# Routing tokens to experts in groups, part of it inside the attention stages

## The edit

The list of experts becomes a region of 2048 rows for each expert in `zs` (8 and 15 regions and one tile), so a token's place needs only its expert and its rank, and no counts of other tiles' tokens ahead of it. The token tiles are routed in groups: in layer 0 tiles 0 to 11 and 12 to 13 inside `self0`, and 14 to 15 in `route` 0; in layer 1 tiles 0 to 11 inside `cross1`, and 12 to 15 in `route` 1. The fill covers all regions with 25 DMAs in three turns of `cross0`. The choice uses `max` and `max_index` per token tile. `moe` reads the row of each tile from a register, its loops on SP and DVE are unrolled. The second half of `w2` is loaded at the start of `self0`. The blocks end without GpSimd's drain.

```diff
-        m["zs0"] = scratch("zs0", [TILES0 * P, ZW0])
+        m["zs0"] = scratch("zs0", [E0 * B * S + P, ZW0])
         m["ys0"] = scratch("ys0", [4 * B * S, D])
-        m["zs1"] = scratch("zs1", [TILES1 * P, ZW])
+        m["zs1"] = scratch("zs1", [E1 * B * S + P, ZW])
         m["ys1"] = scratch("ys1", [4 * B * S, D])
...
+    fills = [(m["zs0"], ZW0, e) for e in range(E0 + 1)] + [(m["zs1"], ZW, e) for e in range(E1 + 1)]
+    m["fills"] = len(fills)
+
+    def fill_slots(pool, which):
+
+        for zs, width, e in which:
+            rows, k = (B * S, NT) if (zs.shape[0] - e * B * S) > P else (P, 1)
+            pool.dma_start(zs[e * B * S:e * B * S + rows, :].rearrange("(p t) d -> p t d", t=k),
+                           m["z"][:, 0:k, 0:width]).then_inc(m["zero_fill"], 16)
...
+            if isinstance(b, int) and b in (0, 1, 2):
+                fill_slots(pool, fills[b * 9:b * 9 + 9])
...
+def dve_best(dve, r, t0, t1):
+
+    n, top = t1 - t0, r["top"]
+    src = r["val"][:, 0:n, :] if r["which"] else r["lg"][:, t0:t1, :]
+    own_step(dve, r, *(dve.max(r["best"][:, i, :], src[:, i, :]) for i in range(n)))
+    own_step(dve, r, *(dve.max_index(r["at"][:, i, :], r["best"][:, i, :], src[:, i, :]) for i in range(n)))
+    own_step(dve, r, dve.tensor_copy(r["atf"][:, 0:n, :], r["at"][:, 0:n, 0:top]))
...
+def dve_choose(dve, r, m, t0, t1):
+
+    n, E, top = t1 - t0, r["E"], r["top"]
+    index = r["jx"][:, 0:E].unsqueeze(1).unsqueeze(1).to_broadcast([P, n, top, E])
...
+    oh, sel = (r[k][:, 0:n * top, :].rearrange("p (n k) e -> p n k e", k=top) for k in ("oh", "sel"))
+    own_step(dve, r, dve.tensor_tensor(oh, index, atf, ALU.is_equal))
+    own_step(dve, r, dve.tensor_reduce(r["ohb"][:, t0:t1, :], oh.rearrange("p n k e -> p n e k"), AX, ALU.max))
+    dve.nop().then_inc(r["oh_ready"], 1)
...
+def dve_place(dve, r, m, t0, t1, bank):
+
+    n, E, top = t1 - t0, r["E"], r["top"]
+    r["places"] += 1
+    dve.wait_ge(r["rank_ready"], r["places"])
+    pos = r["pos"][:, 0:n, :]
+    own_step(dve, r, dve.scalar_tensor_tensor(pos, r["jx"][:, 0:E].unsqueeze(1).to_broadcast([P, n, E]), float(B * S),
...
+def pe_ranks(pe, r, m, nth, t0, t1, bank):
+
+    n, E, ohb = t1 - t0, r["E"], r["ohb"]
+    v = bank[:, 0:n * E].rearrange("p (n e) -> p n e", n=n)
+    pe.wait_ge(r["oh_ready"], nth + 1)
+    ins = pe.matmul(v, m["upper"][:, :], ohb[:, t0:t1, :], start=True, stop=(t1 == 1))
+    for t in range(t1 - 1):
+        lo = max(t + 1 - t0, 0)
+        ins = pe.matmul(v[:, lo:n, :], m["ones"][:, :], ohb[:, t:t + 1, :].to_broadcast([P, n - lo, E]),
+                        start=False, stop=(t == t1 - 2))
...
+def pool_scatter(pool, r, m, nth, pairs):
+
+    width, zs = (ZW0, ZW)[r["which"]], m[f"zs{r['which']}"]
+    pool.wait_ge(r["slots_ready"], nth + 1)
+    for t, k in pairs:
+        r["scatters"] += 1
+        pool.indirect_dma_start(zs, bass.IndirectOffsetOnAxis(m["slots"][:, t, k:k + 1], 0), m["z"][:, t, 0:width], None)\
+            .then_inc(r["sent"], 16)
...
+            if isinstance(b, int) and b == B - 1 and s == 6:
+                ge(pe, f_act, 4 * B)
+                ge(pe, f_dve, 5 * B)
+                pe.wait_ge(m["const_in"], 32)
+                pe_ranks(pe, ro, m, 0, *GA, f_ps)
+            if isinstance(b, int) and b == B and s == 5:
...
+            if isinstance(b, int) and b == B - 1 and s == 1:
+                ge(dve, t_dve, 2 * (B - 2))
+                dve_best(dve, ro, *GA)
+            if isinstance(b, int) and b == B - 1 and s == 3:
+                dve_choose(dve, ro, m, *GA)
+            if isinstance(b, int) and b == B - 1 and s == 7:
+                dve_place(dve, ro, m, *GA, f_ps)
+            if isinstance(b, int) and b == B and s == 0:
+                ge(dve, t_dve, 2 * (B - 1))
+                dve_best(dve, ro, *GB)
+                dve_choose(dve, ro, m, *GB)
+            if isinstance(b, int) and b == B and s == 5:
+                dve_place(dve, ro, m, *GB, f_ps)
 
...
+            if isinstance(b, int) and b == B - 1 and s in (8, 10, 12, 14):
+                ge(pool, t_pool, 2 * (B - 2))
+                pool_scatter(pool, ro, m, 0, [(t, 0) for t in range(3 * (s - 8) // 2, 3 * (s - 8) // 2 + 3)])
+            if isinstance(b, int) and b == B and s == 12:
+                ge(pool, t_pool, 2 * (B - 1))
+                pool_scatter(pool, ro, m, 1, [(t, 0) for t in range(*GB)])
...
+            for e in range(E0):
...
+    last = (NT - 2, NT) if which == 0 else (NT - 4, NT)
+    nth = r["picks"]
...
+                for b in range(4):
+                    shared_h(pe, b)
+            pe_ranks(pe, r, m, nth, *last, ranks)
+            for t in range(NT):
+                ins = pe.matmul(counts[:, 0:E], m["ones"][:, :], r["ohb"][:, t, :], start=(t == 0), stop=(t == NT - 1))
+            ins.then_inc(r["rank_ready"], 1)
             if which == 1:
-                pe.wait_ge(slots_ready, 1)
+                for b in range(4, B):
+                    shared_h(pe, b)
+                pe.wait_ge(r["slots_ready"], nth + 1)
                 for j in range(4):
                     for t in range(4):
...
+            dve_best(dve, r, *last)
+            dve_choose(dve, r, m, *last)
+            dve_place(dve, r, m, *last, ranks)
+            dve.wait_ge(r["rank_ready"], r["places"] + 1)
+            own_step(dve, r, dve.tensor_tensor(cmp, counts[:, 0:E].unsqueeze(2).to_broadcast([P, E, NC]),
+                                               steps.unsqueeze(1).to_broadcast([P, E, NC]), ALU.is_gt))
...
+            own_step(dve, r, dve.tensor_scalar(padded, padded, -1.0, float(NT), ALU.mult, ALU.add))
+            own_step(dve, r, dve.tensor_tensor(own_cmp, own_cmp, padded.unsqueeze(1).to_broadcast([P, tiles, E]), ALU.mult))
+            own_step(dve, r, dve.tensor_reduce(row_f, own_cmp, AX, ALU.add))
+            own_step(dve, r, dve.tensor_tensor(row_f, row_f, jx, ALU.add))
+            own_step(dve, r, dve.tensor_scalar(row_f, row_f, float(E * NT), float(P), ALU.min, ALU.mult))
+            own_step(dve, r, dve.tensor_copy(m["row"][:, 0:tiles], row_f))
...
-            pool.wait_ge(m["zero_fill"], 16 * 6)
-            for k in range(top):
-                pool.wait_ge(slots_ready, k + 1)
-                for t in range(NT):
-                    pool.indirect_dma_start(zs, bass.IndirectOffsetOnAxis(m["slots"][:, k, t:t + 1], 0),
-                                            src[:, t, 0:width], None).then_inc(sent, 16)
-            pool.wait_ge(sent, 16 * NT * top)
+            pool_scatter(pool, r, m, nth, [(t, k) for t in range(*last) for k in range(top)])
+            pool.wait_ge(r["sent"], 16 * NT * top)
 
...
+        dve.tensor_tensor(m["to"][:, j:j + 1], zt[:, u, bass.ds(e + DEST, 1)], m["spill"][:, v:v + 1], ALU.min)\
+           .then_inc(meta_ready, 1)
+
+    def tile_rows(engine, j, n):
+
+        return list(nc.values_load_multi_w_load_instructions(m["row"][0:1, bass.ds(j, n)], engines=[engine],
+                                                             min_val=0, max_val=E * NT * P)[1])
+
+    def load(sp, row, u):
+        sp.dma_start(zt[:, u, :], zs[bass.ds(row, P), :]).then_inc(z_in[u], 16)
...
+            if isinstance(b, int) and b == B - 1:
+                ge(pe, kvq_act, 3 * B)
+                pe_ranks(pe, r, m, 0, *GA, kq_ps)
...
+            if isinstance(b, int) and b == B - 1:
+                ge(dve, ffn_dve, B - 2)
+                dve_probs(dve, r, *GA)
+                dve_best(dve, r, *GA)
+                dve_choose(dve, r, m, *GA)
...
+            if isinstance(b, int) and b == B - 1:
+                dve_place(dve, r, m, *GA, kq_ps)
...
             turns(pool, pool_turn)
+            pool.wait_ge(z_kept, B)
+            pool_scatter(pool, r, m, 0, [(t, k) for t in range(*GA) for k in range(TOP1)])
...
-    with nc.Block() as block:
+    with nc.Block(no_gpsimd_drain=True) as block:
```

More of the change, by code:

```diff
@@ L204, in build @@
         m["sem"] = sem
+        m["router"] = [router(m, which) for which in range(2)]
         cross0(nc, a, m)
@@ L541, in _ @@
             pool.memset(m["cw"], 1.0).then_inc(start, 1)
-            number_rows(pool, m, TOP1 * B * S).then_inc(start, 1)
-            pool.wait_ge(start, 6)
+            pool.memset(m["dest"], 1e6).then_inc(start, 1)
+            pool.iota(m["row"][:, 0:NT], [[1, NT]], base=0, channel_multiplier=NT).then_inc(start, 1)
+            pool.iota(m["row"][:, NT:NT + 2 * U], [[P, 2 * U]], base=TOP1 * B * S, channel_multiplier=1).then_inc(start, 1)
+            pool.wait_ge(start, 8)
+            pool.tensor_copy(m["tokens"][:, :], m["row"][:, 0:NT]).then_inc(start, 1)
+            pool.tensor_copy(m["spill"][:, :], m["row"][:, NT:NT + 2 * U]).then_inc(start, 1)
+            pool.wait_ge(start, 10)
             turns(pool, pool_turn)
+            pool.wait_ge(bo_added, B)
         @block.tensor
@@ L558, in _, with router @@
             turns(dve, dve_turn)
+def router(m, which):
+    E, top = (E0, 1) if which == 0 else (E1, TOP1)
```

(143 more changed lines are left out.)

72 lines of the change are left out of this document (32 added, 40 removed).

## What the kernel has to compute

```python
x = x + _L0_xattn_ref(_layernorm(x), ctx_768, ...)
...
x = x + _msa(_layernorm(x, ln1_w, ln1_b), w_qkv, w_proj)       # 16 heads
one_hot = jax.nn.one_hot(jnp.argmax(xf @ gate_w + gate_b, axis=-1), 8)
x = x + einsum('te,ted->td', one_hot, gelu(xf @ w1[e]) @ w2[e])  # HID 1024
...
x = x + _L1_xattn_ref(_layernorm(x), ctx_768, ...)
probs = softmax(xt @ router_W + router_b)                       # 15 experts
top_p, top_i = jax.lax.top_k(probs, 3)
x = x + relu(xt @ sW1 + sb1) @ sW2 + sb2 + sum_k top_p[k] * expert[top_i[k]](xt)
```

## Where the time went without the edit

| what | value |
|---|---|
| median of three runs | 1170.61 us |
| the profiled execution, and its span | 1167.28 us, 1165.5 us |
| busy share PE, DVE, ACT, POOL | 81%, 48%, 38%, 28% |
| 540 to 550 us (last turns of `self0`), busy in 10 us | PE 8.96, DVE 9.67, ACT 7.96, POOL 7.67 |
| 570 to 606 us, busy in 36 us | PE 2.55, DVE 6.01, POOL 15.52 |
| 895 to 984 us, busy in 89 us | PE 48.47, DVE 27.35, POOL 46.26 |
| the six fills of `zs` | issued 52.8 to 58.6 us, 11.5 to 32.6 us to landing |
| all DMA | 129.26 MB, of which HBM written 44.17 MB |

### Its profile

One profiled execution on the slowest core, in us unless ns is written; L12 is line 12 of the kernel. 1 busy time (PEld: TensorE's weight loads), 2 busy tenths in 40 slices (PEclk: granted clock), 3 DMA queues, 4 the chain that ended last, 5 costly groups with the idle time before them and its releaser, 6 DMA issues. The chain is left out here.

```text
span 1165.5 us, 23057 instructions
## 1 busy us (share of the span) xinstructions
PE 939.4 (81%) x7896; PEld 795.2 (68%) x7897; DVE 557.6 (48%) x1506; ACT 442.0 (38%) x994; POOL 330.6 (28%) x345
## 2 busy tenths in 40 slices
PE   7999999965888978889319999977997850999980
PEld 5677777753778868788219999976886630788860
DVE  2665655653777878778300000004565610455545
ACT  3544444422777766678001111113332200333320
POOL 2210000001354445545330111111110374344440
PEclk9999999986999878989559999998998975999995
DMA  6190000025332223321448555315330132344327
GB/s 217 49 366 30 8 7 0 1 74 166 96 84 80 66 63 96 92 73 30 156 165 293 181 185 181 117 38 179 105 103 1 51 117 102 111 127 126 121 90 288
DMA packets 76569, 129.26 MB, mean 111 GB/s; under 512 B 10096, under 2 KB 55552, under 8 KB 72256
## 3 DMA queue, kind: packets, MB, share of 16 engines
q1 hardware_dynamic: 63616, 91.05, 24.7%
q0 software_dynamic: 9968, 32.64, 7.6%
q10 hardware_dynamic: 2896, 4.35, 1.1%
HBM read 83.85 MB, written 44.17 MB: 110 GB/s over the span
## 5 line engine op out<-in xcount | busy, mean ns | idle before, releaser
L1358 POOL DMA_INDIRECT ys<-r_all,to x85 | 81.4, 957 | 254.5 <-DVE r_all L1329 160.4
L1288 PE MATMUL bank<-w_all,r_all 128*128 x616 | 147.0, 380 | 0.0
L740 ACT ACTIVATE r_all<-bank,r_all 128x256 f32<-128x256 f32 x256 | 108.8, 483 | 56.2 <-DVE r_all L791 54.7
L1288 PEld LDWEIGHTS bank<-w_all,r_all 128*128 128x128 f32 x616 | 110.6, 190 | 12.1 <-issue 0.3
L1295 ACT COPY r_all<-bank 128x256 f32<-128x256 f32 x85 | 31.8, 374 | 166.6 <-PE bank L1234 161.9
L638 PE MATMUL bank<-ident,r_all 128*128 128x128 f32 x512 | 90.8, 306 | 2.3 <-issue 1.7
L1234 PE MATMUL bank<-ident,r_all 128*128 128x128 f32 x170 | 34.2, 284 | 72.0 <-DMA r_all<-zs 40.2
L791 DVE TENSOR_REDUCE r_all<-bank 128x2 f32<-128x512 f32 x128 | 86.0, 680 | 12.9 <-PE bank L628 12.7
L1254 PE MATMUL bank<-r_all,w_all 128*128 128x128 f32 x736 | 88.3, 280 | 3.6 <-DMA w_all<-in_w 3.6
L1254 PEld LDWEIGHTS bank<-r_all,w_all 128*128 128x128 f32 x736 | 86.4, 196 | 4.0 <-issue 3.9
L797 POOL TENSOR_TENSOR r_all<-r_all 128x512 f16<-128x512 f32 x64 | 75.9, 1187 | 45.4 <-ACT r_all L747 45.4
(11 more groups left out here) (192 smaller groups left out, 1818.7 us busy)
## 6 DMA issues: line engine op xcount, KB each, us to landing
w_all<-in_w SPq DMA_DIRECT2D x31, 1024.0 KB, 5.0
r_all<-zs SPq DMA_DIRECT2D x62, 144.0 KB, 2.2
w_all<-in_ew SPq DMA_DIRECT2D x12, 640.0 KB, 4.9
zs<-z_all POOLq DMA_DIRECT2D x3, 2304.0 KB, 23.0
w_all<-k_parts SPq DMA_DIRECT2D x16, 384.0 KB, 4.4
q_parts<-w_all SPq DMA_DIRECT2D x24, 128.0 KB, 2.3
k_parts<-w_all SPq DMA_DIRECT2D x8, 384.0 KB, 2.6
w_all<-q_parts SPq DMA_DIRECT2D x16, 192.0 KB, 3.4
```

The costliest lines, as they stand in the source:

```text
L740: ins = act.activation(p[:, h % 2, q, :], s_ps[h % 2][:, q * S:(q + 1) * S], ACT.Exp, bias=nmax[:, h % 2, q:q + 1])
L1288: ins = pe.matmul(y_ps[p][:, 0:D], hT[:, p, i, :], w2[:, bass.ds(e * (MK * D) + i * D, D)], start=(i == 0), stop=(i == MK - 1))
L1358: pool.indirect_dma_start(ys, bass.IndirectOffsetOnAxis(m["to"][:, j:j + 1], 0), y[:, u, :], None).then_inc(y_out[u], 16)
```

## Measured

Change in run time: +0.91%.

The changed kernel takes 1180.94 us (median; 1179.59 to 1182.67 us), the one before 1170.75 us beside it: a ratio of 1.0091, with a 95% interval of 1.0062 to 1.012. It is slower by 0.9%. The profiled execution has a span of 1177.8 us against 1165.5 us, 12.3 us more.

The account below looks back on a forecast made before the run. The prediction took waits, not matmuls, to bound the path around the change. Its terms, -20 - 7 + 7 + 3 + 5, summed to -12 us, so 1158 us, with a range of 1132 to 1180 us.

Parts of the forecast that it names:

- The fills grow from 12 to 53 MB: First cross-attention: the larger fills, at the rate of before, end well inside the block; no time in the sum.
- the way to the slow side: First cross-attention: 25 fills hold GpSimd up, stalling first turns some 30 us or more, about 1190 us; slower by over 1%: 0.11.
- Route 0, minus 20 us: Route 0: two scatters left and a short vector chain bring the experts' first load from 600.88 to near 581 us.
- The drains of GpSimd at the ends of both expert blocks, minus 7 us: Ends of both expert blocks: drains of 1.9 and 5.1 us go, minus 7 us.
- Self-attention, plus 7 us for the work in its last turns and plus 3 us at its start: Self-attention: some 40 vector instructions and 14 scatters cost 7 us; four more megabytes of w2 ahead in the queue cost 3 us.
- the 7 us for the last turns: Self-attention's last turns: some 40 vector instructions and 14 scatters, with the vector engine busy 9.67 of 10 us, plus 7 us.
- Second cross-attention and route 1, plus 5 us: Route 1: 36 early scatters hold the barrier to near 936 us, the shared MLP follows, first load near 991 us.
- the 53 us: Route 1: shared MLP time after the barrier, as before (896.02 to 948.85 us), so it ends near 989 us.

## Afterwards

### Why the prediction was wrong

**The forecast was a gain of 12 us, to 1158 us, and the kernel took 1180.94 us, 0.9% slower. The main cause is one wait of GpSimd in the first cross-attention.** Nine fills stand in a row there; GpSimd issued seven and was then idle for 41.46 us, until 77.43 us, 0.4 us after the seventh had landed. The layer norm of the next sequence needs a small operation from GpSimd, so the block ended at 284.8 us instead of 255.5 us: 29.3 us, more than the 12.3 us by which the whole span grew. With the same 25 fills and the same bytes issued four per turn instead of nine, the block ended at 256.5 us and the kernel took 1152.4 us, 1.5% faster than before.

The steps of the forecast one by one, each from the same point to the same point as in its sum:

- *"The fills grow from 12 to 53 MB; at the rate of before they end well inside the first cross-attention."* This step failed. It priced the fills as traffic, and as traffic they do cost little: with all bytes written but spread, the block was 1.0 us longer than before. What the sum put at nothing is the engine that issues them. Holding GpSimd up had been named as the way to the slow side, at some 30 us and 1190 us, which is close to the 29.3 us measured; but slower by over 1% was given a chance of only 0.11, and the term was left out of the sum without a reason. In the kernel before, six fills went out in 6.93 us without a wait; that could not bear the step to nine in a row. With this one term put in at its measured 29.3 us, the forecast sum would have been +17 us instead of -12 us.
- *Route 0, minus 20 us, for two scatters in place of 16 and a shorter vector chain.* Right. From the barrier to the first load it took 30.9 us before (570.0 to 600.88 us) and 9.3 us after (616.7 to 625.97 us), minus 21.6 us.
- *The drains of GpSimd at the ends of both expert blocks, minus 7 us.* Right. From the first load to the end of the block the two took 183.0 and 154.2 us before, and 180.6 and 148.1 us after, minus 8.4 us. From barrier to barrier they gained only 4.9 us, since the register reads for the rows of the tiles, 1.9 and 1.7 us more, stand ahead of the first loads; in the forecast these belong to the two terms that end at a first load. The `route` blocks lost a drain ahead of their barriers as well, 1.4 and 4.0 us, which the forecast did not count.
- *Self-attention, plus 7 us for the work in its last turns and plus 3 us at its start.* The sum was too small: 17.4 us. The start cost 4.1 us (95.5 us from the barrier to the first logits before, 99.6 us after). The weights that now stand ahead in the queue show there: PE waited 14.1 us for the first keys to come back from DRAM, and 8.3 us before. The last two turns cost 15.0 us, the turns between gave 1.8 us back. The mis-sized term is the 7 us for the last turns. I had named the vector engine, busy 9.67 of 10 us, as the tight one; but with the 14 scatters taken out of these turns and the vector work left in, they were 11.4 us shorter. A scatter takes 1 to 1.3 us of GpSimd, and GpSimd does its share of the multiplications for the attention there; the matmuls that take these products (128x17, 2048 of them) waited 4.9 us for GpSimd in all, 0.5 us before, and 0.4 us with the scatters taken out.
- *Second cross-attention and route 1, plus 5 us: 36 scatters keep the barrier closed, and the shared MLP comes after them.* The mechanism was right, the sign was not. From the start of the cross-attention to the experts' first load it took 201.5 us before and 198.0 us after, minus 3.5 us. The wait at the barrier came as forecast: the first scatter started at 925.64 us, and the barrier opened at 955.8 us, when the 24th was running and 12 had not begun; I had reckoned with some 28 handed out. The other engines waited 29.6 us (926.18 to 955.8 us). The mis-sized term is the shared MLP: it needed 46.2 us (956.06 to 1002.27 us) instead of the 53 us that I took from the trace of before. Those 53 us hold a wait of 4.09 us of PE for the long vector chain over 16 tiles, which is over 4 tiles now, and no such wait is left. With the 36 scatters issued behind the barrier the two blocks took 183.6 us instead of 195.9 us and the kernel 1169.52 us, so the order of scatters and barrier alone costs 12.3 us, and without it the kernel would have stayed level with the one before. It doesn't explain the miss, though: the forecast had this wait in its sum, and even with it the two blocks are 5.2 us faster than before.

### What to carry to other kernels

A DMA issued from GpSimd costs two things: its bytes, and the time for which GpSimd can't do anything else. Here the second was as long as everything on its way took to land, 41.46 us. Put large bursts where GpSimd owes nobody an answer for that long, or spread them; spreading alone was worth 28.5 us (1180.94 to 1152.4 us). And 36 scatters ahead of a barrier that the other engines wait at weren't hidden, though the barrier doesn't drain GpSimd: the others waited 29.6 us. Put such scatters behind it, beside work that needs no GpSimd.

### What the runs showed of the hardware that was not expected

GpSimd's wait is not set by what is on its way. With nine of the 25 fills in a row it waited with seven fills (15 MB) out, and with four per turn it waited with four or fewer out; but it did not wait with ten out (a small one and nine of layer 1, 21 MB, by 86.7 us). With each fill made half as large it never waited. What fits is an amount of descriptors handed out since the start. By the program a layer-0 fill moves 2048 pieces of 1056 bytes, as the rows in the source are longer than that, and it took 1.1 us or more to issue; a layer-1 fill of 2304 KB has its rows end to end on both sides and took 0.53 us. The traces show the first kind as packets of 4224 bytes, four pieces each, and the second as packets of 18432 bytes. The wait came at the eighth layer-0 fill with layer 0 first, after 7 x 2048 = 14336 pieces; in a run with the fills of layer 1 first it came in the third turn, ahead of the seventh of layer 0, so the layer-1 fills count a little too. The six fills of before held 85 x 128 = 10880 rows and didn't wait. When the wait comes, it lasts until the last DMA on its way has landed: the next fill started 0.4 us after that in two runs, and 0.6 us after it in the third. The Trainium skill, "DMA: Bandwidth & Descriptors", section "SWDGE vs HWDGE vs iDMA", says that GpSimd writes the descriptors of its DMAs into rings in SBUF; a ring that has to be empty before it is used from its start again would look like this. That is an argument and not shown: no run here shows the ring, nor its size.

A `max` took 150 ns on 8 values for each partition and 158 ns on 15 (medians). A `max_index` runs as two instructions, 71 and 159 ns on 8 values, 72 and 168 ns on 15. Both over 12 tiles took 2.9 us in self-attention and 3.1 us in the second cross-attention.
